# A macaron block on one core: attention taken by query halves in a planned order, with the mask added in VectorE's maximum pass

## Chip, cores and metric

One core of a Trainium2 chip. The metric is the device time of one execution in microseconds, the median of the runs. Engine names are as in the profile: PE is TensorE, PEld its loading of weights, DVE VectorE, ACT ScalarE, POOL GpSimd, SP the queue that issues DMAs.

## What is computed

The input is one sequence of 1024 rows and 512 columns in fp32. Three residual steps follow one another: half a feed-forward block, causal attention with 32 heads of 16 columns and a rotary embedding, and the same feed-forward block again with the same weights. Those are given as 4-bit codes with a scale for every 64.

```python
x = x + 0.5 * ffn(layernorm(x))
x = x + attn(layernorm(x))
x = x + 0.5 * ffn(layernorm(x))

def attn(hs):
    q, k, v = split(hs @ qkv_w + qkv_b)          # (1024, 512) each, 32 heads of 16
    q, k = rope(q), rope(k)
    scores = q @ k.T / 4 + (1 - tril(ones)) * -66504.0
    return softmax(scores) @ v @ out_w + out_b

def ffn(x):                                      # M = 1792
    return (silu(x @ Wg.T) * (x @ Wu.T)) @ Wd.T  # Wg, Wu, Wd = NF4_CODE[codes] * absmax
```

## The kernel before

The rows are eight query tiles of 128 (`ST` = 8), in two halves of four (`HT` = 4); the 512 columns are four chunks (`KT` = 4). Nearly every fp32 product is done in three matmuls on a high and a low part of each operand (`xT_hi`, `xT_lo`; `wqkv[0]`, `wqkv[1]`), and accumulates in PSUM, which has eight banks of 512 fp32 columns. Each engine runs its own list of instructions in order, and the engines wait for one another by semaphores.

**Start, first feed-forward block.** ScalarE, VectorE and GpSimd decode the weights, PE multiplies, and the split weights are written to DRAM, from where the second block reads them again. At its end the rows of the second half get their layer norm: VectorE makes statistics and moments (L909, L912), GpSimd the inverse deviation (L569), VectorE the normalised tile (`normalize`, L921), PE turns it (`norm_turn`), ScalarE and VectorE take the high and the low part (L701, L927).

**Projections.** `QKV_PLAN` lists 16 units of q or k (`qk`) and eight value tiles (`v`). A unit goes from PSUM through ScalarE (bias, L762) to the rotary work of VectorE: a shuffle, a product with the sines and a sum (L1017, L1023, L1030); GpSimd makes the product with the cosines (L613). Its high and low parts go through three buffers (`qk_hi`, `qk_lo`) to DRAM rows (`qk_rows`, issued by SP at L484 and L486). `take_v` (L1035) moves a value tile with its bias.

**Stacks.** A head group is four heads (`GROUPS` = 8, `GH` = 4). `load_stack` (L460) reads its q and k rows back in twelve DMAs into one of three pairs of buffers, `stack_q` and `stack_k`: 48 partitions hold the three products of high and low parts, and two more a row of ones (`load_ones`, L465) against the negated row maximum in two parts (`load_max_rows`, L474). One matmul of 50 rows then gives the scores less their maximum.

**Maxima.** `score_max` multiplies 48 rows of a query tile with the keys up to its diagonal (L1344, `MAX_TILES`: 48 head tiles of up to 512 columns in 40 items) in the three side banks 5 to 7. On the diagonal two small bf16 matmuls (L1348, L1350, from `mask_rows` and `ident_rows`) add the mask. `take_max` (L1043) reduces each with one instruction of VectorE into `maxima`; `negate_max` (L1057, L1062, L1065) joins, negates and splits them, `turn_max_rows` turns them in four matmuls for each query half, ScalarE copies them, and SP issues four small DMAs to the stack.

**Steps.** `PV_STEPS` are twelve pairs of a query half and a key tile: four for the lower half, eight for the upper. In a step PE makes the scores of four heads in two pairs (L1399, banks 0 to 3), ScalarE the exponentials (L805), GpSimd clears what lies over the diagonal (L638), and PE multiplies with the values, extended by columns of ones that give the denominators (`v_ext`, L1414, bank 4). At the end of a half `take_ctx` copies bank 4, PE turns it (L1424), VectorE inverts the denominators (L1102) and multiplies (L1104) into `ctx_nat`.

**Order.** `group_plan` writes the order of PE around these steps: the first group's maxima go beside the last projections (`leading`), those of group g + 1 between the steps of group g, in proportion to their columns. VectorE's list is the same order (`ATTEND`). SP's is written by hand. The first stack is loaded in two parts as its rows come out, and stacks 1 and 2 when the projections are done.

```python
plan += [("score", g, n, 0)] + side[:a] + [("score", g, n, 1)] + side[a:b]
```

**After attention.** Tile by tile PE turns the context (L1431), multiplies it with the split output weights (L1273 to L1275), VectorE adds to the residual, and the tiles are normalised for the second feed-forward block. This has 14 pairs of gate and up units (L1200 to L1202) in two query halves, each with a weight load of 1 MB for both halves, and then the products with the down weights (L1217 to L1219) in seven units for either half; the upper half comes first.

## Time and profile before

| | |
|---|---|
| median of 3 runs | 1015.85 us (1006.29 to 1017.7) |
| profiled execution | 1004.95 us |
| its span | 1003.2 us |
| mean granted TensorE clock in it | 0.950 |
| TensorE busy | 878.3 us, 88% of the span |
| VectorE busy | 636.5 us, 63% |
| ScalarE busy | 436.4 us, 43% |
| GpSimd busy | 292.3 us, 29% |

The span runs from the first to the last instruction of the profiled execution; the time of that execution is the device's own and includes a little more. A busy share is a mean over stages of quite different limits, so the share of 88% says nothing of where TensorE waits: the rows below are taken stage by stage. A clock of 1.00 in a row of windows is 2.4 GHz, and 0.50 would be 1.2 GHz all through.

### The profile page before, as it was taken

The page shows a single profiled execution, that of the slowest core. Times are in us where ns is not written, and L with a number is a line of the kernel's source. Part 1 is how long each engine was busy: PE and PEld are TensorE (multiplying, and loading weights), DVE is VectorE, ACT ScalarE, POOL GpSimd, SP SyncE. Part 2 cuts the span into 40 slices and gives each one's busy share as a digit, 9 for nine tenths or more (in the row PEclk, how much of TensorE's full clock was granted, in tenths as well). Part 3 has the DMA queues.
Part 4 walks back from the last instruction along what each step waited for, and adds up shares of the span by engine and source line. Part 5 has one row for each costly group of instructions (what it writes and reads, how often), then busy time and mean ns, then how long its engine had stood idle before and what let it go on. Part 6 is the DMA issues. An engine that isn't in the chain of part 4 may idle for free.

```text
span 1003.2 us, 13587 instructions
## 1 busy us (share of the span) xinstructions
PE 878.3 (88%) x4938; PEld 638.6 (64%) x4938; DVE 636.5 (63%) x841; ACT 436.4 (43%) x548; POOL 292.3 (29%) x293
## 2 busy tenths in 40 slices
PE   1649999996678989986899999999898999999997
PEld 1437777775466868754455455554377888888885
DVE  6888999999993668765688888888055111112131
ACT  4548666666561413221466666666822011011120
POOL 5445545456663026640042333212200000000000
PEclk9979999998788999985799999999989999999999
DMA  6213333333224824339242355220020232233555
GB/s 161 90 64 126 125 125 125 125 125 105 89 100 178 310 83 160 107 114 118 56 63 31 38 66 66 40 28 2 2 84 1 95 115 84 86 123 105 190 196 181
DMA packets 38529, 102.38 MB, mean 102 GB/s; under 512 B 12479, under 2 KB 16447, under 8 KB 31295
## 3 DMA queue, kind: packets, MB, share of 16 engines
q1 hardware_dynamic: 38476, 101.69, 35.9%
q8 instruction: 32, 0.52, 0.2%
q14 instruction: 21, 0.16, 0.1%
HBM read 68.63 MB, written 32.65 MB: 101 GB/s over the span
## 4 chain that ended last, share of the span: by engine, by line
PE 57%; DVE 20%; issue 9%; ACT 7%; DMA 4%; POOL 1%; SPq 1%; DVEq 1%; ACTq 0%; POOLq 0%
PE ps L1414 6%; PE ps L1344 6%; PE ps L1200 6%; PE ps L1202 5%; PE ps L1201 5%; PE ps L1217 4%; PE ps L1219 4%; PE ps L1218 4%; ACT lines L660 4%; PE ps L1399 4%; DVE lines L884 3%; DVE maxima L1043 3%; DVE lines L868 2%; DVE t_neg L860 2%; DMA stack_q<-max_rows 2%
## 5 line engine op out<-in xcount | busy, mean ns | idle before, releaser
L1043 DVE TENSOR_REDUCE maxima<-ps 128x1 f32<-128x512 f32 (+3 forms) x320 | 186.2, 631 | 54.1 <-PE ps L1350 36.0
L1200 PE MATMUL ps<-xT_hi,wT 128*128 128x512 f32 x448 | 178.8, 399 | 25.6 <-DVE hid L897 19.8
L805 ACT ACTIVATE probs<-ps 128x1024 f32<-128x1024 f32 (+1 forms) x192 | 148.8, 810 | 107.5 <-PE ps L1399 105.5
L1202 PE MATMUL ps<-xT_lo,wT 128*128 128x512 f32 x448 | 175.6, 392 | 0.0
L1201 PE MATMUL ps<-xT_hi,wT 128*128 128x512 f32 x448 | 175.5, 392 | 0.0
L1344 PE MATMUL ps<-stack_k,stack_q 48*128 48x512 f32 (+3 forms) x384 | 125.7, 411 | 3.1 <-DVE maxima L1043 1.0
L897 DVE TENSOR_TENSOR hid<-silu_g,ps 128x512 f32 (+1 forms) x56 | 38.2, 682 | 126.6 <-PE ps L1202 126.6
L1200 PEld LDWEIGHTS ps<-xT_hi,wT 128*128 128x128 f32 x448 | 84.6, 189 | 51.2 <-DVE hid L897 14.2
L1217 PE MATMUL ps<-wT,hs 128*128 128x512 f32 x224 | 93.3, 417 | 25.9 <-POOL hs L365 16.4
L638 POOL TENSOR_SCALAR_AFFINE_SELECT probs<-probs 128x256 f32<-128x256 f32 x128 | 52.2, 408 | 213.1 <-ACT probs L805 210.2
L1399 PE MATMUL ps<-stack_q,stack_k 50*128 50x512 f32 (+3 forms) x384 | 98.3, 416 | 10.6 <-DMA stack_q<-max_rows 9.2
L1344 PEld LDWEIGHTS ps<-stack_k,stack_q 48*128 48x128 f32 x384 | 63.7, 195 | 59.5 <-DVE maxima L1043 48.9
L660 ACT ACTIVATE lines<-t_neg 128x1024 f32<-128x1024 bf16 x63 | 64.1, 1049 | 76.7 <-DVE t_neg L860 76.7
L1202 PEld LDWEIGHTS ps<-xT_lo,wT 128*128 128x128 f32 x448 | 84.7, 189 | 18.2
L1201 PEld LDWEIGHTS ps<-xT_hi,wT 128*128 128x128 f32 x448 | 84.8, 189 | 16.8
L660 ACT ACTIVATE lines<-t_code 128x1024 f32<-128x1024 bf16 x84 | 86.1, 1050 | 12.3 <-POOL t_code L533 11.3
L1218 PE MATMUL ps<-wT,hs 128*128 128x512 f32 x224 | 91.1, 407 | 0.0
L1219 PE MATMUL ps<-wT,hs 128*128 128x512 f32 x224 | 90.9, 406 | 0.0
L691 ACT ACTIVATE silu_g<-ps 128x512 f32<-128x512 f32 x56 | 33.0, 590 | 127.5 <-PE ps L1202 127.5
L1414 PE MATMUL ps<-probs,v_ext 128*32 128x512 f32 (+3 forms) x768 | 83.7, 509 | 1.2 <-POOL probs L638 0.9
L1399 PEld LDWEIGHTS ps<-stack_q,stack_k 50*128 50x128 f32 x384 | 51.7, 189 | 36.6 <-ACT probs L805 18.6
L539 POOL TENSOR_TENSOR w_scaled<-lines 128x1024 f32<-128x1024 f32 x21 | 50.2, 2389 | 70.2 <-DVE lines L884 63.9
(108 smaller groups left out, 1413.2 us busy)
## 6 DMA issues: line engine op xcount, KB each, us to landing
wT<-weights_split SPq DMA_DIRECT2D x35, 1024.0 KB, 4.8
weights_split<-wT SPq DMA_DIRECT2D x21, 1024.0 KB, 4.9
stack_q<-qk_rows SPq DMA_DIRECT2D x42, 128.0 KB
stack_k<-qk_rows SPq DMA_DIRECT2D x42, 128.0 KB
qk_rows<-qk_hi SPq DMA_DIRECT2D x16, 256.0 KB, 2.0
qk_rows<-qk_lo SPq DMA_DIRECT2D x16, 256.0 KB, 2.0
codes<-in_L_ffn_gate_q SPq DMA_DIRECT2D x14, 256.0 KB, 4.5
codes<-in_L_ffn_up_q SPq DMA_DIRECT2D x14, 256.0 KB, 4.7
```

The costliest lines, as they stand in the source:

```text
L660: act.activation(lines[:, LINE_SLOT[name], :], src[:, u, :], ACT.Copy, bias=b, scale=a).then_inc(lines_ready, 1)
L805: act.activation(probs[step % 3][pair][:, :, c:HALF], ps[:, 2 * pair:2 * pair + 2, c:HALF], ACT.Exp, scale=float(D) ** -0.5).then_inc(exp_ ...
L1043: dve.tensor_reduce(maxima[:, c // BANK, st, heads[0]:heads[-1] + 1:2], ps[:, side_bank(item), 0:len(heads) * width].rearrange("p (j n) -> ...
L1200: pe.matmul(bank, w[0], xT_hi[:, kt, cols], start=kt == 0, stop=False)
L1201: pe.matmul(bank, w[1], xT_hi[:, kt, cols], start=False, stop=False)
L1202: ins = pe.matmul(bank, w[0], xT_lo[:, kt, cols], start=False, stop=kt == KT - 1)
L1217: pe.matmul(bank, a[0], w[0], start=first and j == 0, stop=False)
L1218: pe.matmul(bank, a[1], w[0], start=False, stop=False)
L1219: ins = pe.matmul(bank, a[0], w[1], start=False, stop=last and j == 1)
L1344: ins = pe.matmul(ps[:, bank, end - width:end], stack_q[g % 3][rows, a, st * P:(st + 1) * P], stack_k[g % 3][rows, a, c:c + width], start= ...
L1399: ins = pe.matmul(ps[:, 2 * pair + j, c:HALF], stack_k[g % 3][rows, pair, kt * P:(kt + 1) * P], stack_q[g % 3][rows, pair, half * HALF + c ...
L1414: ins = pe.matmul(ps[32 * j:32 * (j + 1), PV_BANK, c:HALF], v_ext[:, kt, GH * g + j, :], probs[step % 3][j // 2][:, j % 2, c:HALF], start= ...
```

## The change

The work of attention is cut into sixteen periods, `PERIODS`: a period is a query half with a head group. The eight periods of the lower half (queries 0 to 511) come first, then the eight of the upper. Each has its own stack: six buffers for the lower half, whose keys end at 512, and three for the upper (`STACKS`).

The order of all engines from the projections to the middle of the second feed-forward block comes from `middle_orders`. It holds a table of costs for each item, what the item needs, and the queues ("streams") in which items of a kind stand, and lets every engine take the item that can start first, PE by the rank of the stream. What it writes (`ORDERS`, one list for each engine) is then run through by each engine in place of the written order. Side banks are in two rings: "low", banks 0 to 3, for projections, "side", banks 5 to 7, for all else.

Further parts of the change:

- `mask_wide`, 0 and on its last 128 columns the causal mask, is added by VectorE: `tensor_tensor_reduce` (L1234) reads the tile and the mask, writes the sum back to PSUM and the maximum to one column of `row_top`. It takes one head at a time. In the upper half it starts from the maximum of the keys below 512 (`low_top`, L1226, an unmasked reduction for each head). The mask matmuls, `mask_rows`, `ident_rows`, `ident_bf16`, `causal_mask` and eight copies of rows fall away.
- The maxima of a period are turned by one transposition (L1488) to 32 rows, go out to DRAM in one DMA (L659) and back into the stack in two (L666).
- `EARLY` = 3: the stacks of periods 0, 1 and 2 are loaded beside the projections, later ones after the last. SP's queue is in the planner's order; it stands there with 0.6 or 0.8 us for a load of twelve DMAs, and 3.5 to land.
- q and k rows go out through two buffers instead of three.
- The output weights are read and split, and the bias is added to the residual (GpSimd), after the last lower period. The lower half's output projection stands beside the upper periods.
- The second feed-forward block has buffers of its own (`xT2_hi`, `hid2`, ...). The first three gate units of the lower half (`PRELUDE` = 3) stand in the planned part; then come units 3 to 13 for both halves, units 0 to 2 for the upper, and the down units, lower half first. There are 31 weight loads instead of 28.

```diff
-        PV_STEPS = [(half, kt) for half in range(2) for kt in range((half + 1) * HT)]
+        PERIODS = [(half, g) for half in range(2) for g in range(GROUPS)]
+        STEPS = [(p, kt) for p, (half, g) in enumerate(PERIODS) for kt in range((half + 1) * HT)]
+        PRELUDE = 3
+        EARLY = 3
+        RING_SIZE = {"low": 4, "side": 3}
...
+        def middle_orders():
...
+                free = [("score", p - len(STACKS[half]), PERIODS[p][0] * HT + HT - 1, 1)] if turn else projected if p >= EARLY else []
+                add("sp", f"load{half}", ("load", p), 0.6 + 0.2 * half, rows + free, landing=3.5)
+                for k, (st, c, width, heads) in enumerate(MAX_TILES[half]):
+                    columns = len(heads) * width
+                    masked = c + width == (st + 1) * P
+                    takers["max", p, k] = ("take_max", p, k)
+                    add("pe", "max", ("max", p, k), 0.06 + columns * 0.00045, [("load", p)], [("max", p, k)], rows=heads[0] % 2)
+                    add("dve", "max", ("take_max", p, k), 0.07 * (len(heads) if masked else 1) + columns * 0.00104, [("max", p, k)])
...
+                add("sp", "rows", ("rows_out", p), 0.1, [("take_rows", p)], landing=2.2)
+                add("sp", "rows", ("rows_in", p), 0.2, [("rows_out", p)], landing=2.2)
...
+            LAG, SOON = 0.07, 0.03
...
-                dve.tensor_reduce(maxima[:, c // BANK, st, heads[0]:heads[-1] + 1:2],
-                                  ps[:, side_bank(item), 0:len(heads) * width].rearrange("p (j n) -> p j n", n=width),
-                                  AX.X, ALU.max).then_inc(side_taken["dve"], 1)
...
+                        if c > 0:
+                            least = low_top[:, p % 2, st % HT, j:j + 1]
+                            dve.wait_ge(*taken(("max", p, MAX_TILES[half].index((st, 0, BANK, [j])))))
+                        ins = dve.tensor_tensor_reduce(tile, tile, mask_wide[:, BANK - width:BANK], 1.0, least, ALU.add, ALU.max,
+                                                       top[:, j:j + 1])
...
-                    if diagonal:
-                        pe.matmul(ps[:, bank, end - P:end], ident_rows[half_rows, 0, :], mask_rows[half_rows, 0, :],
-                                  start=False, stop=False, tile_position=(jj * SLOT, 0))
-                        ins = pe.matmul(ps[:, bank, end - SLOT:end], ident_rows[half_rows, 1, :],
-                                        mask_rows[half_rows, 1, SLOT:P], start=False, stop=True,
-                                        tile_position=(jj * SLOT, 0))
...
+                if kind == "ones":
+                    half, b, _ = stack_of(at_item[0])
+                    if at_item[0] >= EARLY:
+                        sp.wait_ge(side_ready, max(ready_count(("qk", QK_UNITS - 1)), ready_count(("v", ST - 1))))
...
+                if kind == "load":
+                    p = at_item[0]
+                    g = PERIODS[p][1]
+                    half, b, turn = stack_of(p)
+                    if turn:
+                        sp.wait_ge(scored, 2 * LAST_STEP[p - len(STACKS[half])] + 2)
...
+                    if kt == 0 and pair == 0:
+                        pe.wait_ge(max_rows_in, 32 * (p + 1))
```

**SP's queue from the last rows of the projections.** First before the change: `qk_rows` are the rows of q and k in DRAM, `stack_q1` and `stack_k1` the buffers of head group 1, `max_rows` the negated maxima.

```order
L484 DMA qk_rows<-qk_hi0_76 128x512
L486 DMA qk_rows<-qk_lo0_79 128x512
L465 DMA stack_k1_87<-one_rows 2x2048 x2
L460 DMA stack_q1_84<-qk_rows 16x2x1024
L460 DMA stack_k1_87<-qk_rows 16x2x1024
...
L460 DMA stack_k1_87<-qk_rows 16x2x1024
L474 DMA stack_q0_83<-max_rows 2x512 x4
L465 DMA stack_k2_88<-one_rows 2x2048 x2
L460 DMA stack_q2_85<-qk_rows 16x2x1024
...
L500 DMA raw_wo_93<-in_L0_attn_out_w 128x4x512
L474 DMA stack_q0_83<-max_rows 2x512 x4
L474 DMA stack_q1_84<-max_rows 2x512 x8
```

The rows of maxima of the first group stood behind one stack, and those of the second half and of group 1 behind a second. Now, from the last row DMA: the first digit behind `stack_q` or `stack_k` is the query half, the second the buffer. Between the pieces shown stand the rest of each stack's twelve loads; ahead of this piece stand the loads of `stack_q03` to `stack_q05`, with a wait for the last projection before them.

```order
L628 DMA qk_rows<-qk_lo1_80 128x512
L653 DMA stack_q00_82<-qk_rows 16x2x512
L653 DMA stack_k00_91<-qk_rows 16x2x512
...
L653 DMA stack_q10_88<-qk_rows 16x2x512
L653 DMA stack_k10_97<-qk_rows 16x2x1024
...
L635 DMA stack_k11_98<-one_rows 2x2048 x2
L653 DMA stack_q11_89<-qk_rows 16x2x512
L653 DMA stack_k11_98<-qk_rows 16x2x1024
...
L635 DMA stack_k12_99<-one_rows 2x2048 x2
L653 DMA stack_q12_90<-qk_rows 16x2x512
L653 DMA stack_k12_99<-qk_rows 16x2x1024
...
L659 DMA max_row_parts<-max_rows 32x128
L653 DMA stack_q01_83<-qk_rows 16x2x512
L653 DMA stack_k01_92<-qk_rows 16x2x512
```

After the last row DMA stand five loads of twelve DMAs each, for stacks 00, 10, 11, 12 and 01, with the ones of two of them. The `L659` row is the first hop of period 3's maxima. Its second hop stands a little further on:

```order
L653 DMA stack_q01_83<-qk_rows 16x2x512
L653 DMA stack_k01_92<-qk_rows 16x2x512
L666 DMA stack_q03_85<-max_row_parts 2x2x512 x2
L659 DMA max_row_parts<-max_rows 32x128
L666 DMA stack_q04_86<-max_row_parts 2x2x512 x2
```

The second hop (`L666`) of period 3 stands behind the whole load of `stack_q01` and `stack_k01`, and from there on the hops of the periods follow one another.

**VectorE, maxima of a head group's upper queries.** Before the change, in the steady state: `maxima` takes the reductions, `ctx_nat` the context.

```order
L1043 TENSOR_REDUCE maxima<-ps 128x2 x2
L1043 TENSOR_REDUCE maxima<-ps 128x1 x4
L1102 RECIPROCAL inv_den<-ps 128x16
L1104 TENSOR_TENSOR ctx_nat<-ps,inv_den 128x4x64
L1043 TENSOR_REDUCE maxima<-ps 128x2 x2
L1043 TENSOR_REDUCE maxima<-ps 128x1 x16
L1057 TENSOR_TENSOR row_max<-maxima 128x16
L1062 TENSOR_SCALAR neg_max<-row_max 128x16
L1065 SCALAR_TENSOR_TENSOR neg_max<-row_max,neg_max 128x16
```

After the change, at the end of one upper period and the start of the next (`ISA ps,row_top<-ps,mask_wide,low_top` is the pass of L1234 for one head, `ISA row_top 128x1` its second instruction):

```order
L1245 TENSOR_SCALAR neg_max<-row_top 128x4x4
L1247 SCALAR_TENSOR_TENSOR neg_max<-row_top,neg_max 128x4x4
L1253 RECIPROCAL inv_den<-ps 128x16
L1255 TENSOR_TENSOR ctx_nat_107<-ps,inv_den 128x4x64
L1226 TENSOR_REDUCE low_top<-ps 128x1 x4
L1234 ISA ps,row_top<-ps,mask_wide,low_top 128x128
L1234 ISA row_top 128x1
L1234 ISA ps,row_top<-ps,mask_wide,low_top 128x128
...
L1226 TENSOR_REDUCE low_top<-ps 128x1 x4
L1234 ISA ps,row_top<-ps,mask_wide,low_top 128x256
L1234 ISA row_top 128x1
```

A reduction of a tile on the diagonal has become one pass for each head with a second instruction of one column, and the step that joined the two maxima (L1057) is gone.

**PE, the last step of a head group's half.** Before the change: L1414 are probabilities times values, L1424 a turn of the context, L1399 scores, L1344 a maximum's product and L1348 and L1350 the mask.

```order
L1414 MATMUL ps<-probs_97,v_ext 32x512 x2
L1344 MATMUL ps<-stack_k_87,stack_q_84 128x512
L1399 MATMUL ps<-stack_q_83,stack_k_86 128x512 x2
L1344 MATMUL ps<-stack_k_87,stack_q_84 128x512
L1424 MATMUL ps<-ident,ctxT 128x128 x4
L1399 MATMUL ps<-stack_q_83,stack_k_86 128x512 x2
L1344 MATMUL ps<-stack_k_87,stack_q_84 128x256
L1348 MATMUL ps<-mask_rows,ident_rows 128x128
L1350 MATMUL ps<-mask_rows,ident_rows 128x64
L1344 MATMUL ps<-stack_k_87,stack_q_84 128x256
```

After the change, at the end of a lower period (L1407 are maxima, L1504 scores, L1523 probabilities times values, L1532 the turn of the context, L1488 that of the maxima):

```order
L1532 MATMUL ps<-ident,ctxT 128x128 x4
L1407 MATMUL ps<-stack_k_92,stack_q_83 128x128 x4
L1504 MATMUL ps<-stack_q_86,stack_k_95 128x256 x2
L1504 MATMUL ps<-stack_q_86,stack_k_95 128x128 x2
L1523 MATMUL ps<-probs_104,v_ext 32x384 x2
L1523 MATMUL ps<-probs_105,v_ext 32x384 x2
L1488 MATMUL ps<-ident,neg_max 32x128
L1407 MATMUL ps<-stack_k_92,stack_q_83 128x256 x4
L1407 MATMUL ps<-stack_k_92,stack_q_83 128x384
L1504 MATMUL ps<-stack_q_86,stack_k_95 128x128 x2
L1504 MATMUL ps<-stack_q_87,stack_k_96 128x512 x2
L1523 MATMUL ps<-probs_100,v_ext 32x256 x2
```

The mask's matmuls are gone from between the maxima, those of another period's stack stand beside the scores, and the turn of the maxima is a single matmul.

## Rows read from the trace of the kernel before

**Rows 1.** Head of the page and part 1: busy us, share, instructions of each engine
```profile
span 1003.2 us, 13587 instructions
...
PE 878.3 (88%) x4938; PEld 638.6 (64%) x4938; DVE 636.5 (63%) x841; ACT 436.4 (43%) x548; POOL 292.3 (29%) x293
```

**Rows 2.** Windows: start:end, us, busy us (x) of PE, PEld, DVE, ACT, POOL, PEclk, DMA, GB/s
```profile
361.40:451.20 89.80, 81.47 (x381) 63.12 (x379) 68.42 (x114) 24.17 (x38) 49.81 (x40) 0.94 0.33 112
451.20:486.00 34.80, 24.55 (x146) 13.91 (x146) 20.08 (x38) 6.00 (x9) 3.28 (x8) 0.66 0.89 124
520.00:682.50 162.50, 153.92 (x1406) 84.91 (x1402) 133.17 (x249) 105.90 (x141) 49.97 (x97) 1.00 0.37 46
...
729.00:772.80 43.80, 39.42 (x185) 31.96 (x183) 26.03 (x49) 9.62 (x17) 4.03 (x12) 0.88 0.13 49
772.80:998.00 225.20, 223.96 (x984) 184.49 (x984) 38.48 (x46) 30.77 (x41) 0.00 (x0) 1.00 0.36 126
```

**Rows 3.** Timeline of PE, a group's maxima: start, us, line, operation
```profile
593.26 0.23 PE L1348 MATMUL ps<-mask_rows,ident_rows 64*128 64x128 bf16 x1
...
593.35 0.44 PE L1344 MATMUL ps<-stack_k,stack_q 48*128 48x256 f32 x2
```

**Rows 4.** Timelines of VectorE and GpSimd, 366 to 370 and 593 to 601
```profile
366.71 0.36 DVE L912 BATCH_NORM_AGGREGATE moments<-stats 128x2 f32<-128x6 f32 x4
...
367.77 0.69 DVE L1023 TENSOR_TENSOR turned<-turned,sinT 128x512 f32<-128x512 f32 x1
...
369.38 0.20 POOL L569 TENSOR_TENSOR rstd<-rstd_tmp 128x4 f32<-128x4 f32 x1
...
593.27 0.25 DVE L1102 RECIPROCAL inv_den<-ps 128x16 f32<-128x16 f32 x1
593.56 0.42 DVE L1104 TENSOR_TENSOR ctx_nat<-ps,inv_den 128x256 f32<-128x256 f32 x1
...
595.66 2.95 DVE L1043 TENSOR_REDUCE maxima<-ps 128x1 f32<-128x512 f32 x5 [0.48 <-PE ps L1344]
599.05 1.49 DVE L1043 TENSOR_REDUCE maxima<-ps 128x1 f32<-128x384 f32 x3 [0.44 <-PE ps L1350]
```

**Rows 5.** Groups of VectorE, 361 to 452: operation xcount, busy us, mean ns, idle before
```profile
L1030 DVE TENSOR_TENSOR turned<-turned,by_cos 128x512 f32<-128x512 f32 x16 | 18.8, 1178 | 1.8 <-POOL by_cos L613 1.7
L1023 DVE TENSOR_TENSOR turned<-turned,sinT 128x512 f32<-128x512 f32 x16 | 14.2, 886 | 0.0
L1017 DVE STREAM_SHUFFLE turned<-biased 128x512 f32<-128x512 f32 x16 | 11.8, 739 | 0.0
...
L1035 DVE TENSOR_TENSOR v_ext<-ps,v_bias 128x512 f32<-128x512 f32 x8 | 5.4, 686 | 10.3 <-PE ps L1312 10.1
...
L912 DVE BATCH_NORM_AGGREGATE moments<-stats 128x2 f32<-128x6 f32 x4 | 0.4, 152 | 0.0
...
L1062 DVE TENSOR_SCALAR neg_max<-maxima 128x16 fp32r<-128x16 f32 x1 | 0.2, 176 | 0.0
```

**Rows 6.** Timeline of SP's queue: the twelve loads of one stack, first and last
```profile
384.10 0.33 SPq L460 DMA_DIRECT2D stack_q<-qk_rows  x1
...
389.14 0.42 SPq L460 DMA_DIRECT2D stack_k<-qk_rows  x1
```

**Rows 7.** Chain of waits, 474 to 486: start, us, what
```profile
475.10 10.54 DMA stack_q<-max_rows
```

**Rows 8.** Windows: 14 us in which a full stack is loaded
```profile
514.00:528.00 14.00, 12.45 (x115) 6.82 (x114) 11.58 (x21) 8.99 (x13) 6.74 (x10) 1.00 0.93 115
```

**Rows 9.** Timeline of PE: last probabilities times values, a turn, the last matmul
```profile
721.94 1.06 PE L1414 MATMUL ps<-probs,v_ext 128*32 128x512 f32 x8
...
739.44 0.60 PE L1431 MATMUL ps<-ident,ctx_nat 128*128 128x128 f32 x4
...
997.61 0.39 PE L1219 MATMUL ps<-wT,hs 128*128 128x512 f32 x1
```

**Rows 10.** Timeline of ScalarE: exponentials of the last group
```profile
717.54 5.40 ACT L805 ACTIVATE probs<-ps 128x1024 f32<-128x1024 f32 x6 [0.36 <-PE ps L1399]
```

1227 lines of the change are left out of this document (668 added, 559 removed).

## The prediction, as it was put on record

> **What bounds the kernel now.** I read the page's head first (one core, 1003.2 us, TensorE busy 88%, VectorE 63%) [rows 1], then cut the span into stretches by what TensorE does [rows 2]. The projections take 361.4 to 451.2. In 451.2 to 486 TensorE is busy 24.6 of 34.8 us at a granted clock of 0.66, so partly at 1.2 GHz. From 520 to 682.5 five head groups run in a steady state of 162.5 / 5 = 32.5 us each, TensorE busy 95% and VectorE 82%. 682.5 to 729 drains the last groups, 729 to 772.8 is the output projection with the norms at a clock of 0.88, and then come 225.2 us of feed-forward with TensorE busy 99%. Three things can be won: TensorE's time in the steady groups, the holes of 451 to 486, and the serial piece 729 to 772.8. The first 361.4 us and the matmuls of the feed-forward stay as they are; eight small copies that fall away at the start lie beside the first loads and are worth nothing.
>
> **Masks.** On TensorE each masked head costs two small matmuls. The first starts at 593.26, the next tile's matmul at 593.35 [rows 3]: 0.09 us for the pair, 32 pairs a group, 3 us. The turning of the maxima falls from two sets of four matmuls to two single ones, some 1.5 us. TensorE's need falls from 0.95 x 32.5 = 31 us a group to about 26.
>
> On VectorE a reduction of 512 columns takes 2.95 / 5 = 0.59 us, one of 384 columns some 0.47, (1.49 - 0.55) / 2 [rows 4]; by the same step 256 columns are 0.34 and 128 columns 0.21. The masked pass isn't in this trace, nor is the second instruction (an output of one column) that the order shows behind each. I take the columns as those of a reduction, and the second instruction as the step between two small aggregations, (0.36 - 0.15) / 3 = 0.07 us [rows 4, 5]; where the running maximum is read as a scalar, I add 0.06. Bounds: 0, if it hides under the next pass, and 0.25, the reciprocal of 16 columns [rows 4]; the aggregations are the nearest row, since they too write a column or two. A low period (a head group over queries 0 to 511) then costs 4 x (0.21 + 0.34 + 0.47 + 0.59) + 16 x 0.07 = 7.6 us, a high one 16 x 0.59 + 6.4 + 16 x 0.13 = 17.9; with 0.55 for each negation (two instructions of 0.18 [rows 5], and as much again for the wait for the last maximum) and 0.67 for each context (0.25 + 0.42 [rows 4]) the two make 28.0 us a group. That is more than TensorE's 26: VectorE becomes what bounds attention, at 28 us instead of 32.5. A rule of the Trainium skill speaks against the change here (VectorE: DVE Perf Modes, The TRN2 errata): a pass that reads PSUM pays 120 cycles of 0.96 GHz ahead of its columns, 0.66 us for 512. The trace has 0.59, so the sum keeps 0.59; by the rule the 384 passes would be 27 us dearer.
>
> **Projections, to 453.** VectorE now waits first for the inverse deviation, ready at 369.6 [rows 4]. Behind it stand four norm tiles of two passes and eight value tiles of one, 16 x 0.69 = 11.0 us, the rotary work of 16 units (18.8 + 14.2 + 11.8 = 44.8) [rows 5], the maxima of periods 0 to 2 (3 x 7.6 = 22.8) and three negations (1.7): 80.3 us. With 3 us of waiting for the first stack this is 453, against 451.2 before. Two buffers instead of three for rows on their way out cost nothing as long as VectorE's queue is this full; the loads ahead of them in SP's queue hold them up by some 10 us, and with that cover gone it would be 5 us.
>
> **The load burst, to 505.** Each stack is 12 DMAs, and SP needs (389.14 - 384.10) / 11 = 0.46 us for each [rows 6], so 5.5 us a stack and 0.6 for its ones; the planner's table has 0.6 to 0.8 us for a load. Seven stacks may go only once the projections are done, and all of them (3, 4, 5, 6, 8, 9, 10) stand in SP's queue ahead of the maxima rows of period 3, whose two hops have load 7 between them. From 453: loads 3 to 5 with their ones until 471.4, ones 8 and the last two row DMAs 472.7, load 6 478.2, loads 8 to 10 with ones 495.9. The first hop of rows 3 lands at some 499, load 7 issues until 501.7, the second hop lands near 505. That such small rows wait behind stack data this trace shows: 10.54 us for rows of maxima [rows 7]. The scores of period 3 are wanted after the maxima of periods 3, 4 and the first of 5: load 3 is in at 461, then 20.8 us of VectorE, 482. TensorE's queue is in order, with all later maxima and scores behind the wait, so VectorE, ScalarE and GpSimd run dry as well: 23 us, 482 to 505.
>
> **Periods 3 to 13, to 696.** VectorE's work from there: the rest of period 5 (4.3), periods 6 and 7 (15.2), periods 8 to 15 (8 x 17.9 = 143.2), ten negations (5.5), ten contexts (6.7), one projected tile (2.0): 177 us, 682. The stacks of periods 12 to 15 are reloaded only when the scores of three periods earlier are through, and their first maxima stand 5 to 7.4 us behind that. A full stack of 1.5 MB kept all DMA engines busy for 13.6 us of the 14 at 115 GB/s [rows 8]; the 1.15 MB of a high one is 10.2 us by that, and 7.5 if the issue alone sets it (5.5, and 2 to land). I take 8.0, since half of its DMAs have the half-width form of rows 6, which kept up with the issue: waits of 0.6, 3, 1 and 3, 8 us. For queues that fall out of step with the plan, and TensorE at 1.2 GHz for some us after each stand [rows 2], 6 us: 696.
>
> GpSimd's split of the output weights and its bias additions (18 us) lie between the selections of period 7 and those of period 8, whose first is 20 us away; gone that cover, they would hold TensorE for as long as they last.
>
> **Periods 14 and 15, to 734.** No maxima are left. Scores 8.3 us, probabilities times values 13.8 (1.0 for 512 columns), three projected tiles of 12 x 0.228 (223.96 / 984 [rows 2]) + 0.65 = 3.4 each, four norm turns of four 2.6 (0.60 each), small turns 1.5 [rows 9]: 36.4, with waits 38. ScalarE's exponentials, 5.40 / 6 = 0.90 [rows 10], are 14.3 us a period and stay under it.
>
> **Tail and feed-forward.** Three gate units (72 matmuls, 16.4), four projected tiles (13.6), five turns (3.2): 33.2, with the chain through the second inverse deviation 35: 769. The other 25 gate units and 14 down units are 936 matmuls, 213.0 us, and 1.2 us of waiting as in the last row of rows 2: 983.2. Now 17 weight loads in a row have to keep a beat of 5.4 us instead of 14, which I cost at nothing, since the DMA share there is 0.36. From the last matmul's end (998.0) to the end of the span are 5.2 us [rows 9]: 988.4.
>
> The profiled execution took 1004.95 us for a span of 1003.2; the same 1.75 gives 990.2, 1.5% less. The median of the three runs, 1015.85, lies 10.9 above it; I put half of that on top, 996.
>
> **Rivals.** (1) The plan holds: the DMAs keep out of the way. The half-width loads of rows 6 speak for it in the high periods; SP's 0.46 us speaks against it in the burst. Without both waits the span is 988.4 - 23 - 8 = 957, on the runs' footing 965. (2) The masked pass is dear, and the kernel slower: each pass costs 0.25 us (the reciprocal) and not 0.07 beyond its columns, 256 times on the engine that now bounds: + 46 us, 1034 in span, 1042 on the runs' footing. It is slower by over 1% from + 0.12 us a pass on. For it: VectorE's passes over SBUF went from 0.69 to 1.18 us beside GpSimd [rows 4, 5], and the masked pass reads its mask from SBUF. Against: the value tiles, which read PSUM and SBUF in the same stretch, kept 0.69 [rows 5]. (3) The reloads take the 13.6 us of rows 8: waits of 30 instead of 8 us, 1010 in span, 1018 on the runs' footing, no change.
>
> **How the numbers follow.** My forecast 0.45 (its own range 978 to 1014), plan holds 0.20, dear pass 0.20, slow reloads 0.15. A change within 1% can't be told from none here. Of the forecast three fifths lie more than 1% under (0.27) and the rest within; rival 1 adds 0.20: faster 0.47. Within 1%: 0.17 of the forecast and 0.08 of rival 3, 0.25. Slower: rival 2, 0.07 of rival 3 and the rest of the forecast, 0.28. The range leaves out the lower half of rival 1 and the upper half of rival 2: 957 to 1038.
>
> **What would show it.** Right: SP issues loads for 43 us without a pause after the last value projection; TensorE stands some 20 us behind the third period, released by the rows' DMA; VectorE is busy over 90% and TensorE near 90% in the high periods; the masked pass of 512 columns takes about 0.6 us, its companion under 0.1; four short waits for stacks; first gate near 734. Wrong: no stand there (rival 1); a companion of 0.2 us or a pass over 0.75 (rival 2); waits of 8 us for stacks (rival 3); no waiting of TensorE for VectorE in the high periods.

## The result, and the profile after

| | before | after |
|---|---|---|
| median of the runs | 1011.07 us (4 runs) | 1072.67 us (4 runs, 1070.78 to 1078.95) |
| ratio to before | | 1.0617, 95% interval 1.0524 to 1.0709 |
| span of the profiled execution | 1003.2 us | 1069.5 us |

The changed kernel is 6.2% slower, 62 us; 996 had been forecast, with a range up to 1038. Executions of one kernel differ by some per cent, at a lower mean clock where they are longer, and so each ratio and interval, here and in the experiments, leaves out those that stand clear above the others, while the medians are of all. The head of its page, beside [rows 1]:

```profile
span 1069.5 us, 12850 instructions
...
PE 903.3 (84%) x4314; PEld 618.9 (58%) x4314; DVE 647.6 (61%) x1153; ACT 427.6 (40%) x548; POOL 288.6 (27%) x292
```

The windows of the changed kernel, cut where its work changes (start:end, us, busy us of PE, PEld, DVE, ACT, POOL, PEclk, DMA share, GB/s), beside [rows 2]:

```profile
364.00:466.60 102.60, 94.65 (x356) 65.15 (x354) 74.44 (x191) 22.97 (x39) 47.58 (x38) 0.88 0.29 97
466.60:504.80 38.20, 33.11 (x176) 16.16 (x176) 21.19 (x85) 18.34 (x28) 12.79 (x26) 0.55 0.59 136
504.80:536.30 31.50, 0.80 (x4) 0.51 (x5) 1.97 (x10) 0.65 (x2) 0.41 (x1) 0.51 0.97 112
536.30:572.00 35.70, 35.70 (x193) 17.60 (x197) 22.97 (x91) 17.32 (x28) 8.43 (x21) 0.52 0.02 4
572.00:775.40 203.40, 173.74 (x1022) 76.44 (x1015) 151.71 (x419) 99.59 (x136) 44.16 (x83) 0.86 0.26 47
775.40:816.10 40.70, 38.44 (x253) 18.17 (x251) 12.81 (x26) 26.47 (x38) 8.42 (x22) 0.96 0.01 2
816.10:1064.30 248.20, 245.73 (x1097) 200.89 (x1092) 52.36 (x73) 37.91 (x52) 2.00 (x6) 1.00 0.36 127
```

They are the projections; the first scores; a stand in which TensorE does nothing; lower periods; the rest of the maxima; the last two periods; the feed-forward with the tail. Three things strike the eye. TensorE stood for 31.5 us in one piece. The clock column, 1.00 in the steady groups before, is 0.55, 0.51 and 0.52 from 466.6 to 572, and 0.86 after that. And the last row is as it should be. What TensorE waited for between 460 and 800 (engine, what it waited for, us in total, times, longest):

```profile
PE ps L1407 <- ACT max_rows L947: 28.0, 1, 28.0
PE ps L1407 <- DMA stack_k<-qk_rows: 25.4, 5, 6.4
```

The first is the stand: ScalarE's copy of the next maxima waited for `max_rows` to leave, and the chain of waits shows why that took so long. Of the second, 2.1 us are a wait for a lower stack at 474.8; the other four, 5.0, 5.9, 5.9 and 6.4 us, are for reloaded stacks of the upper periods, 23.3 us together.

```profile
517.59 14.75 DMA max_row_parts<-max_rows
532.63 3.62 DMA stack_q<-max_row_parts
```

A DMA of 16 KB took 14.75 us to land. SP's queue ahead of it (start, us, line, what):

```profile
468.98 0.33 SPq L653 DMA_DIRECT2D stack_q<-qk_rows  x1
...
517.06 0.42 SPq L653 DMA_DIRECT2D stack_k<-qk_rows  x1
517.59 0.87 SPq L659 DMA_DIRECT2D max_row_parts<-max_rows  x1
```

SP issued loads from 469.0 to 517.5 with hardly a pause. And since the transfers of the upper stacks (DMA share 0.97 in the window of the stand) had fallen behind their issue, the rows then waited for those as well.

Of a reload of an upper stack, first and last issue and the landing, in SP's timeline and the chain:

```profile
680.63 0.31 SPq L653 DMA_DIRECT2D stack_q<-qk_rows  x1
...
686.00 0.42 SPq L653 DMA_DIRECT2D stack_k<-qk_rows  x1
```

```profile
686.00 5.64 DMA stack_k<-qk_rows
```

11.0 us from 680.63 to 691.64, as with the other three (11.0 to 11.3).

VectorE's passes in an upper period (timeline: start, us, line, operation):

```profile
768.90 0.62 DVE L1234 CUSTOM_DVE_ANT_0 ps<-ps,mask_wide,low_top 128x384 f32<-128x384 f32 x1
769.44 0.14 DVE L1234 DVE_READ_ACCUMULATOR2_ANT row_top<- 128x1 f32 x1
769.44 0.62 DVE L1234 CUSTOM_DVE_ANT_0 ps<-ps,mask_wide,low_top 128x384 f32<-128x384 f32 x1
...
769.98 2.63 DVE L1226 TENSOR_REDUCE low_top<-ps 128x1 f32<-128x512 f32 x4
...
772.52 0.75 DVE L1234 CUSTOM_DVE_ANT_0 ps<-ps,mask_wide,low_top 128x512 f32<-128x512 f32 x1
773.19 0.14 DVE L1234 DVE_READ_ACCUMULATOR2_ANT row_top<- 128x1 f32 x1
773.19 0.75 DVE L1234 CUSTOM_DVE_ANT_0 ps<-ps,mask_wide,low_top 128x512 f32<-128x512 f32 x1
```

A masked pass of 384 columns is followed by the next after 0.54 us, one of 512 after 0.67. The second instruction takes 0.14 us, but the next pass starts with it, so it costs nothing. The four plain reductions of 512 take (772.52 - 769.98) / 4 = 0.64 each.

### The profile page after: what moved, and what is told of

Read it like the earlier page. It is cut to its first block, busy times and chain, and to the rows that moved or that the text cites. A ratio compares the mean times of both kernels' runs of the same rounds, so it can differ in the third digit from the quotient of the medians.

```text
span 1069.5 us, 12850 instructions
## 1 busy us (share of the span) xinstructions
PE 903.3 (84%) x4314; PEld 618.9 (58%) x4314; DVE 647.6 (61%) x1153; ACT 427.6 (40%) x548; POOL 288.6 (27%) x292
## 4 chain that ended last, share of the span: by engine, by line
PE 53%; DVE 18%; issue 9%; ACT 6%; DMA 6%; SPq 5%; POOL 2%; DVEq 1%; ACTq 0%; POOLq 0%
PE ps L1407 7%; PE ps L1523 7%; PE ps L1422 5%; PE ps L1424 5%; PE ps L1423 5%; SPq L653 5%; ACT lines L806 4%; PE ps L1504 4%; DVE lines L1020 3%; DMA stack_k<-qk_rows 3%; DVE t_neg L996 2%; PE ps L1439 2%; PE ps L1441 2%; PE ps L1440 2%; DVE lines L1004 2%
## 5 line engine op out<-in xcount | busy, mean ns | idle before, releaser
L1407 PE MATMUL ps<-stack_k,stack_q 48*128 48x512 f32 (+3 forms) x384 | 130.6, 488 | 62.0 <-DMA stack_k<-qk_rows 29.4
L1407 PEld LDWEIGHTS ps<-stack_k,stack_q 48*128 48x128 f32 x384 | 61.1, 221 | 149.7 <-DVE row_top L1234 34.9
L1504 PE MATMUL ps<-stack_q,stack_k 50*128 50x512 f32 (+3 forms) x384 | 95.9, 446 | 9.1 <-DVE v_ext L1200 3.3
L1226 DVE TENSOR_REDUCE low_top<-ps 128x1 f32<-128x512 f32 x128 | 81.7, 683 | 33.5 <-PE ps L1407 32.9
L1523 PE MATMUL ps<-probs,v_ext 128*32 128x512 f32 (+3 forms) x768 | 99.9, 604 | 1.2 <-ACT ctxT L965 0.7
L1234 DVE CUSTOM_DVE_ANT_0 ps<-ps,mask_wide 128x128 f32<-128x128 f32 (+3 forms) x128 | 59.5, 517 | 64.4 <-PE ps L1407 64.3
L1163 DVE TENSOR_TENSOR hid<-silu,ps 128x512 f32<-128x512 f32 x28 | 19.2, 686 | 117.5 <-PE ps L1424 117.5
L1424 PE MATMUL ps<-xT_lo,wT 128*128 128x512 f32 x224 | 87.3, 390 | 0.0
L1504 PEld LDWEIGHTS ps<-stack_q,stack_k 50*128 50x128 f32 x384 | 54.2, 231 | 29.2 <-ACT probs L958 16.5
L1338 PE MATMUL ps<-wT,hs 128*128 128x512 f32 x112 | 48.5, 433 | 24.7 <-POOL hs L526 16.4
L1234 DVE CUSTOM_DVE_ANT_0 ps<-ps,mask_wide,low_top 128x128 f32<-128x128 f32 (+3 forms) x128 | 64.0, 553 | 5.3 <-PE ps L1407 5.0
L850 ACT ACTIVATE silu<-ps 128x512 f32<-128x512 f32 x28 | 16.7, 598 | 126.0 <-PE ps L1424 125.9
```

Of the source, the lines that this page charges most:

```text
L1234: ins = dve.tensor_tensor_reduce(tile, tile, mask_wide[:, BANK - width:BANK], 1.0, least, ALU.add, ALU.max, top[:, j:j + 1])
L1407: ins = pe.matmul(ps[:, side_bank(("max", p, k)), h * width:(h + 1) * width], q[rows, j // 2, st % HT * P:(st % HT + 1) * P], kk[rows, j / ...
L1424: ins = pe.matmul(bank, a[0], xT2_lo[half][:, kt, :], start=False, stop=kt == KT - 1)
L1504: ins = pe.matmul(ps[:, 2 * pair + j, c:HALF], stack_k[half][b][rows, pair, kt * P:(kt + 1) * P], stack_q[half][b][rows, pair, c:HALF], st ...
L1523: ins = pe.matmul(ps[32 * j:32 * (j + 1), PV_BANK, c:HALF], v_ext[:, kt, GH * g + j, :], probs_of(step)[j // 2][:, j % 2, c:HALF], start=k ...
```

## The experiments

Times are medians; the ratio is to the kernel before on the same chip, with its 95% interval. In e4 five upper periods are computed on a stack of earlier heads, so its result is wrong, and only its time is of use.

| run | us | before | ratio |
|---|---|---|---|
| e1 rows first | 1056.35 | 1014.58 | 1.041 (1.031 to 1.052) |
| e2 fill of 48 rows | 1093.79 | 1014.58 | 1.081 (1.069 to 1.093) |
| e3 no mask | 1064.76 | 1014.58 | 1.049 (1.038 to 1.059) |
| e4 no reload | 1038.46 | 1014.58 | 1.026 (1.018 to 1.034) |
| e5 one pause, on before | 1053.37 | 1016.05 | 1.028 (1.015 to 1.041) |
| e6 five pauses, on before | 1079.61 | 1016.05 | 1.057 (1.044 to 1.069) |
| e7 late maxima | 1062.00 | 1016.05 | 1.041 (1.027 to 1.055) |
| e8 four buffers | 1030.10 | 1016.05 | 1.015 (1.010 to 1.021) |
| e9 fill of full rows | 1071.93 | 1014.73 | 1.060 (1.049 to 1.072) |
| e10 four buffers, filled | 1027.54 | 1014.73 | 1.016 (1.006 to 1.026) |
| e11 five pauses, filled | 1046.97 | 1014.14 | 1.032 (1.024 to 1.041) |
| e12 before, filled | 1018.14 | 1014.14 | 1.000 (0.993 to 1.006) |
| e13 lower fill of 512 | 1059.61 | 1023.82 | 1.034 (1.024 to 1.044) |
| e14 lower fill of 256 | 1057.86 | 1023.82 | 1.032 (1.018 to 1.046) |

**e1.** The rows of maxima ahead of the loads:

```diff
+                late = [("rows_in", 3 + max(0, p - 8))] if 7 <= p <= 10 else []
-                add("sp", f"load{half}", ("load", p), 0.6 + 0.2 * half, rows + free, landing=3.5)
+                add("sp", f"load{half}", ("load", p), 0.6 + 0.2 * half, rows + free + late, landing=3.5)
```

> Only the planner's rule for SP's queue is changed: load 7 and the loads of periods 8, 9, 10 wait for the rows of maxima of periods 3, 3, 4, 5. Theory A (the burst ahead of the rows of period 3 makes TensorE stand from 504.8 to 536.3, and the half clock until 572 is a consequence): the stand shrinks from 31 to under 10 us and the kernel comes out 22 to 40 us under the changed kernel (1032 to 1050). Rival B (VectorE's masked passes bound this stretch, the stand only shows it): no change beyond 1%, since VectorE's work is the same. Rival C (the same bytes must be moved anyway and the wait comes back at the loads of periods 8 to 10): under 10 us gained, with waits of TensorE for stacks 8, 9 or 10 in its place.

```profile
PE ps L1408 <- DMA stack_k<-qk_rows: 20.4, 5, 5.9
PE ps L1408 <- ACT max_rows L948: 11.1, 1, 11.1
```

The one long wait went from 28.0 to 11.1 us, and the ratio from 1.062 to 1.041, some 20 us: theory A a little under its lower edge. Rival B is out, and rival C too, since the waits for stack data, 20.4 us, are no longer than before (25.4). What is missing of the gain may lie in the clock: in the profiled execution one stretch ran at half speed that hadn't in the changed kernel.

```profile
670.00:720.00 50.00, 46.49 (x200) 20.08 (x196) 29.38 (x81) 19.00 (x24) 4.47 (x11) 0.50 0.18 25
```

**e3.** The masked pass alone:

```diff
-                        ins = dve.tensor_tensor_reduce(tile, tile, mask_wide[:, BANK - width:BANK], 1.0, least, ALU.add, ALU.max,
-                                                       top[:, j:j + 1])
+                        ins = dve.tensor_reduce(top[:, j:j + 1], tile, AX.X, ALU.max)
```

> Each masked pass is replaced by a plain maximum reduction of the same tile; the mask and the start from the lower maximum are left out. By the trace of the changed kernel a pass of 256 columns comes every 0.405 us and one of 384 every 0.54, against 0.34 and 0.47 of a reduction, so some 0.07 us in 256 passes, 18 us of VectorE. Theory A: VectorE isn't what bounds while TensorE waits for data or runs at half clock; 0 to 8 us gained. Rival B (the masked pass is the dear part): 18 us or more gained, up to 30.

1.049 against 1.062; the intervals overlap (1.038 to 1.059 and 1.052 to 1.071). Some 13 us, between the two theories, and less than the runs of this one kernel differ by (1054 to 1077). The far ends of the two intervals are some 33 us apart, so the masked pass doesn't explain the whole 62.

**e4.** The reloads without their data:

```diff
-                    for r in range(3):
+                    for r in range(0 if half and turn else 3):
```

> The loads of periods 11 to 15 move no data (the periods are computed on the stack that is in their buffer; SP's wait for the scores of three periods earlier stays), so the five waits of TensorE for stack data, 25.4 us together, go. Theory A: 25 us gained by the waits, and some 10 to 25 more by the clock, which was 0.66 to 0.90 in the ten microseconds after each (1023 to 1048). Rival B (VectorE bounds the upper periods, and the waits lie beside its work): under 10 us gained. The share of VectorE from 640 to 770 tells: over 0.9 by A, unchanged (0.65 to 0.7) by neither.

```profile
590.00:640.00 50.00, 49.44 (x202) 21.28 (x201) 36.71 (x100) 22.66 (x28) 19.10 (x23) 0.59 0.12 44
640.00:740.00 100.00, 95.67 (x638) 41.66 (x638) 90.25 (x247) 62.03 (x84) 16.17 (x40) 1.00 0.01 3
```

1.026 against 1.062: 36 us for waits of 23.3 (19 to 53 by the far ends of the intervals, so this run alone doesn't show that more than the length is paid). From 640 to 740 the clock is 1.00 all through, VectorE is busy 90% and TensorE 96%: near the steady state that the prediction had described, without its waits. Rival B is out. But from 590 to 640 the clock was 0.59, although TensorE was busy 99% and waited for no DMA: these waits are not all that lowers it.

Do waits cost more than their length? The next runs measured that by itself.

**e5 and e6.** The kernel before, where nothing of the change is, with waits of TensorE put in. Each is a chain of small DMAs, issued by SP after the scores of step 7 (`groups` and `K`: [3] and 14, or [2, 3, 4, 5, 6] and 3):

```diff
+                if g in groups:
+                    sp.wait_ge(scored, 2 * (NPV * g + 8))
+                    for k in range(K):
+                        sp.dma_start(pause_rows, one_rows[0][:, 0:64]).then_inc(paused, 16)
+                        sp.wait_ge(paused, 16 * (groups.index(g) * K + k + 1))
...
+                    if g in groups and (n, pair) == (8, 0):
+                        pe.wait_ge(paused, 16 * K * (groups.index(g) + 1))
```

> The kernel before, with one stand of TensorE made on purpose: in head group 3, ahead of the scores of step 8, it waits for a chain of 14 small DMAs of SP, each issued when the one before has landed; nothing else is changed. The length T of the stand is read from the trace (some 14 x 2 = 28 us). Theory A1 (a stand costs its length and the half clock after it): the kernel is slower by T and 10 to 20 us more, 38 to 48 us over the kernel before, with a granted clock of 0.50 for some 30 us behind the stand. Rival A2 (only the length counts): slower by T alone, within 5 us.

> As the run with one stand, but five short ones, in head groups 2 to 6, of 3 small DMAs each (some 6 us each, T = 30 in all). Theory A1: each is followed by a stretch at half clock of 10 us or more, and the kernel is slower by T and 25 to 60 us more, so more than with one stand of the same total length. Rival A2: slower by T alone, less what the buffers between the engines take up, 15 to 30 us.

```profile
PE ps L1408 <- DMA pause_rows<-one_rows: 22.0, 1, 22.0
```

```profile
PE ps L1408 <- DMA pause_rows<-one_rows: 11.5, 5, 2.8
```

```profile
500.00:800.00 300.00, 281.97 (x1802) 142.80 (x1794) 170.30 (x314) 137.13 (x183) 60.38 (x122) 0.66 0.22 28
526.00:544.00 18.00, 18.00 (x89) 8.46 (x88) 9.03 (x16) 7.11 (x8) 1.27 (x1) 0.50 0.24 28
```

One wait of 22.0 us costs 29 us by the ratio (15 to 42), less than the 38 to 48 of A1, and so leaves open by itself whether more than its length is paid. Five waits of 11.5 us together, half as long, cost 58 us (45 to 70). In the profiled execution of e6 the clock was 0.66 from 500 to 800, where [rows 2] have 1.00: behind the first pause, 2.6 us up to 580.0, it was 0.50 until 635. Theory A1 holds, and A2 is out: with the length alone the five would have cost less than the one.

Two things limit this. The mean clock was 0.856 in this execution and up to 0.886 in the other five of e6, so 0.66 is more than the usual loss; but all six lie under the kernel before, 0.93 to 0.952 in eleven of 13. And the second row lies ahead of the first pause: there the clock fell behind a wait of 1.5 us for the maxima, and such waits, up to 1.5 us, don't lower it in the profiled execution of the kernel before. So the clock can fall without a pause too, in one execution and not in the next; what decides it no run here shows.

**e2 and e9.** Can the clock be held? Matmuls whose result is overwritten stand ahead of the waits; in e2 64 of 48 rows at the long stand and 24 at each reload, in e9 8 of full rows at each reload. First the edit of e2 at a reload, then that of e9:

```diff
+                if k == 0 and turn and half:
+                    wait_side_bank(("max", p, 0))
+                    _, ob, _ = stack_of(p - 1)
+                    for _ in range(24):
+                        pe.matmul(ps[:, side_bank(("max", p, 0)), :], stack_q[1][ob][0:KA, 0, 0:P],
+                                  stack_k[1][ob][0:KA, 0, 0:BANK], start=True, stop=True, tile_position=(0, 0))
```

```diff
+                if k == 0 and turn and half:
+                    wait_side_bank(("max", p, 0))
+                    for _ in range(8):
+                        pe.matmul(ps[:, side_bank(("max", p, 0)), :], ident[:, :], v_ext[:, 0, 0:16, :].rearrange("p h d -> p (h d)"), start=True, stop=True)
```

> 64 matmuls of 512 columns stand in TensorE's queue where it stood at 504.8, and 24 ahead of the wait for each reloaded upper stack; their results are overwritten, all else is as in the changed kernel. The waits stay; only TensorE's activity in them is new. Theory A1 (the clock is part of the price: 0.50 from 536 to 572 and in parts of 600 to 770): the clock after each wait is 1.00 and the kernel is 15 to 40 us faster (1033 to 1058). Rival A2 (the waits alone are the price; at half clock TensorE still keeps up with VectorE): within 5 us of 1073, or up to 10 slower where the filling matmuls overrun a wait.

> As the changed kernel, but ahead of the wait for each of the five reloaded upper stacks TensorE has 8 matmuls of 128 rows by 128 columns of weights and 512 columns of data (the identity by values), whose results are overwritten. The earlier fill was of 48 rows, and the clock fell to 0.50 under it although TensorE was busy all the time. Theory A3 (what holds the clock is how much of the array works, not that TensorE is busy): under this fill the granted clock stays at 1.00 through the waits and after them, and the kernel is 5 to 20 us faster than the changed kernel, though the fill takes 6 to 7 us at each wait of 5. Rival A4 (any wait of another engine, or the load itself, lowers the clock, whatever TensorE does): the clock falls to 0.50 behind each wait as before and the kernel is 0 to 15 us slower.

Windows of 2 us around a reload, first e2, then e9:

```profile
654.00:656.00 2.00, 2.00 (x10) 1.66 (x11) 1.70 (x6) 2.00 (x3) 0.00 (x0) 1.00 1.10 131
656.00:658.00 2.00, 2.00 (x9) 1.56 (x8) 0.00 (x0) 0.16 (x1) 0.00 (x0) 0.74 0.88 101
658.00:660.00 2.00, 2.00 (x7) 1.50 (x6) 0.00 (x0) 0.00 (x0) 0.00 (x0) 0.50 0.04 5
```

```profile
662.00:664.00 2.00, 2.00 (x5) 0.97 (x6) 1.32 (x6) 1.76 (x2) 0.00 (x0) 1.00 1.04 116
664.00:666.00 2.00, 2.00 (x6) 0.87 (x5) 0.00 (x0) 0.00 (x0) 0.00 (x0) 1.00 0.74 85
```

```profile
640.00:750.00 110.00, 107.12 (x585) 46.20 (x584) 75.24 (x207) 53.12 (x71) 12.97 (x32) 1.00 0.30 44
```

In both TensorE is busy all the time. Under matmuls of 48 rows the clock falls to 0.50 while they run, here, at two more reloads and under the 64 at the long stand; at the remaining two reloads it stayed at 1.00 under them (5.9 and 5.7 us of matmuls), and behind the last of these it fell. Under full rows it stays at 1.00 at all four reloads that TensorE had waited for, from 640 to 750. So A3 is shown for the clock and A4 is out. In time neither theory of e2 came true: it was no quicker than the changed kernel but 19 us slower by the ratio (1.081 against 1.062; the intervals overlap a little). Nor did e9 move, where A3 had said 5 to 20 us faster (1.060 against 1.062). An estimate fits that: five fills of 7.1 us stand where there were waits of 23.3 us, 12 us more, and the clock missing from 640 to 770 in the changed kernel was worth some 14 us at most.

**e11.** The five pauses again, with 4 matmuls of full rows ahead of each:

```diff
+                    if g in [2, 3, 4, 5, 6] and (n, pair) == (8, 0):
+                        for _ in range(4):
+                            pe.matmul(ps[:, 0, :], ident[:, :], v_ext[:, 0, 0:16, :].rearrange("p h d -> p (h d)"), start=True, stop=True)
```

> The kernel before with the same five stands of TensorE (three chained small DMAs each, as in the run with five pauses, which came out 57 us over the kernel before for 11.5 us of waiting), but with 4 matmuls of full rows (128 by 128 by 512 columns, 3.5 us) in TensorE's queue ahead of each wait. The waits themselves stay. Theory A3 (most of the 57 us is the half clock that a stand leaves behind, and a full array holds the clock): the clock stays at 1.00 behind the stands and the kernel is 10 to 25 us over the kernel before. Rival A4 (the price is the wait and its consequences in the queues, and the clock is a companion): 50 to 75 us over it, since the fill is added.

```profile
564.03 3.70 PE L1406 MATMUL ps<-v_ext,ident 128*128 128x512 f32 x8
```

```profile
500.00:800.00 300.00, 281.54 (x2142) 156.00 (x2141) 193.61 (x362) 161.67 (x222) 70.12 (x148) 0.94 0.24 35
```

The clock is 0.94 instead of 0.66, and the ratio falls from 1.057 to 1.032, two intervals that don't overlap, although TensorE has 20 matmuls more to do, 20.7 us (four fills of 3.70 and one of 5.85, at half clock). By their mean clocks the executions part as well: 0.921 to 0.945 here, 0.856 to 0.886 in e6. The fills cover the waits, of which none is left. The 33 us over the kernel before (24 to 42), more than A3's 10 to 25 and less than A4's 50 to 75, are the fills' own time and a stretch at 0.50 (628 to 645) that no pause had called up. This is the clearest of the runs. Of the 58 us of e6 the fill gave back 25 net, so 46 with its own 20.7; less the 11.5 us of waits that it covered, some 34 us are left for the clock, by this rough estimate more than half.

**e12.** The kernel before with such a fill at its own two waits (4 ahead of the scores of the first group, 2 ahead of those of its upper half):

```diff
+                    if g == 0 and (n, pair) in ((0, 0), (4, 0)):
...
+                        for _ in range(2 if n else 4):
+                            pe.matmul(ps[:, 0 if n else PV_BANK, :], ident[:, :], v_ext[:, 0, 0:16, :].rearrange("p h d -> p (h d)"), start=True, stop=True)
```

> The kernel before with 4 such matmuls ahead of its own wait for the rows of maxima of the first group (6.75 us, 462.5 to 469.2) and 2 ahead of that for the second half (2.5 us, 483 to 485.7); nothing else is changed. The clock was at 0.50 from 457 to 480 and from 487 to 493. Theory A3: it comes back earlier, and the kernel is 3 to 10 us faster than the kernel before (998 to 1008). Rival: at half clock already when the fill begins, the fill takes 7 us and the clock comes back no earlier; within 4 us of the kernel before.

```profile
470.00:480.00 10.00, 9.68 (x95) 5.86 (x94) 7.46 (x15) 5.80 (x9) 3.28 (x8) 1.00 1.03 130
480.00:500.00 20.00, 15.75 (x89) 7.85 (x87) 7.99 (x15) 7.19 (x9) 0.00 (x0) 0.66 0.14 43
```

The clock came back earlier, but fell again from 480 to 500; 0.9996 (0.993 to 1.006) is no difference. The gain of 3 to 10 us that A3 had forecast isn't there; what 6 matmuls in one place gain is less than this measurement can tell.

**e7.** The first stack loads at 5.6 us in the planner's table:

```diff
+                add("sp", f"load{half}", ("load", p), 0.6 + 0.2 * half if p >= EARLY else 5.6, rows + free, landing=3.5)
```

> The planner gives 5.6 us of SP (its measured issue) to each of the first three stack loads instead of 0.6; all else is the changed kernel. TensorE's wait of 3 to 4 us for the first stack in 390 to 400 goes, and with it the half clock of 397 to 413 by theory A1: the last projection ends some 10 us earlier (457 instead of 466.6) and the kernel is 5 to 12 us faster. Rival B2 (the chain of ScalarE, VectorE and GpSimd through two buffers, 4.6 us a unit, sets the end of the projections): the end stays at 464 to 467 and the time within 4 us, whatever the clock does there.

```profile
400.00:430.00 30.00, 30.00 (x71) 16.59 (x71) 18.53 (x65) 3.47 (x6) 7.67 (x6) 0.54 0.36 115
```

```profile
400.00:430.00 30.00, 30.00 (x114) 17.31 (x113) 26.76 (x93) 5.81 (x10) 10.86 (x9) 0.99 0.39 130
```

The wait for the first stack (4.0 us) went; one of 1.8 us for VectorE took its place, the clock fell all the same, a little later, and the last projection still ended at 464, as rival B2 had said. But in e1 (second row), whose order is that of the changed kernel up to there and which had the wait for the stack (4.6 us), the clock was back at once, and it ended at 458.2, against 465.3 in the changed kernel. So about 7 of the 13.6 us by which the projections were late are the clock's, by one execution of each. The ratio, 1.041, overlaps with that of the changed kernel (1.027 to 1.055 and 1.052 to 1.071), so a gain isn't shown.

**e8.** Everything that was found against waits: a fourth buffer for upper stacks (q at 168 KiB, k at 0, loaded once the output weights are split), honest costs, rows ahead of loads, GpSimd's products reordered.

```diff
-        STACKS = ((0, 8, 16, 28, 36, 44), (116, 128, 140))
+        STACKS = ((0, 8, 16, 28, 36, 44), (116, 128, 140, 168))
...
+                late = [("rows_in", p - 2)] if 5 <= p <= 7 else [("rows_in", p - 3)] if 8 <= p <= 10 else []
+                add("sp", f"load{half}", ("load", p), 5.6, rows + free + late, landing=2.7 + 2.9 * half)
...
+                    + ([("cos", i + 1)] if i + 1 < QK_UNITS else []))
```

> A version made to keep TensorE from standing: a fourth buffer for upper stacks (each of periods 12 to 15 is then loaded a period earlier), the planner's costs of loads as measured (5.6 us of SP, 2.7 or 5.6 to land), rows of maxima ahead of stack loads in the low periods, and the cosine product of the next unit ahead of GpSimd's low part. Theory A: the four waits for reloaded stacks (23 us) and their half clock go (-45 as in the run without reloads moved data would say 34), and 16 from the rows: 1015 to 1030, about level with the kernel before. Rival B (SP's 5.6 us for each of eight loads in the low periods, 45 us and more for 6 periods of 8 us, is itself the bound): a new series of short waits in periods 3 to 8 with half clock, 1030 to 1055.

```profile
460.00:620.00 160.00, 148.02 (x684) 70.12 (x684) 98.67 (x329) 61.54 (x96) 48.80 (x90) 0.54 0.41 76
620.00:730.00 110.00, 105.45 (x702) 45.40 (x695) 97.53 (x272) 73.08 (x98) 16.15 (x40) 0.97 0.24 35
```

What TensorE waited for longest between 463 and 700:

```profile
PE ps L1510 <- DVE v_ext L1206: 6.8, 1, 6.8
PE ps L1510 <- ACT probs L964: 2.5, 5, 0.7
```

The length of a period, from one negation of maxima to the next, here and in e4 (VectorE's timeline):

```profile
665.71 0.18 DVE L1251 TENSOR_SCALAR neg_max<-row_top 128x16 fp32r<-128x16 f32 x1
...
686.36 0.18 DVE L1251 TENSOR_SCALAR neg_max<-row_top 128x16 fp32r<-128x16 f32 x1
```

```profile
552.19 0.18 DVE L1245 TENSOR_SCALAR neg_max<-row_top 128x16 fp32r<-128x16 f32 x1
...
562.27 0.18 DVE L1245 TENSOR_SCALAR neg_max<-row_top 128x16 fp32r<-128x16 f32 x1
```

And the window of that period in e4:

```profile
552.19:562.27 10.08, 10.00 (x73) 4.73 (x69) 8.36 (x37) 5.86 (x10) 3.21 (x9) 0.84 0.02 5
```

The upper periods are now as planned: clock 0.97, no wait for stacks, one period in 20.6 us. (In e4 a lower one took 10.1, at a clock of 0.84.) In the lower half the clock was 0.54 from 460 to 620. 1030 us, 1.5% over the kernel before: at the upper edge of theory A and at rival B's lower edge. But the series of short waits that rival B named isn't there: TensorE was busy 148.0 of those 160 us, more than half of the rest is one wait for the last value tile, and the list has none for a stack or for rows of maxima.

**e10, e13, e14.** The same with fills of full rows: 8 in the wait for the last value tile; or one of 512, or of 256 columns, ahead of the first scores of each lower step (`FC`):

```diff
+                        for _ in range(8):
+                            pe.matmul(ps[:, PV_BANK, :], ident[:, :], mask_wide[:, :], start=True, stop=True)
                         for item in RINGS["low"][-4:]:
...
+                    if half == 0 and pair == 0:
+                        pe.matmul(ps[:, 0, 0:FC], ident[:, :], mask_wide[:, 0:FC], start=True, stop=True)
```

> The version with four upper buffers, with 8 such matmuls of full rows (the identity by the mask) in the 6.8 us in which TensorE waits for the last value tile, 455.7 to 462.7, ahead of the first scores. Theory A3: the clock, which fell to 0.50 in that wait and stayed there until 494, stays at 1.00 through the wait; periods 0 to 2 then take 15 us less and the kernel comes to 1010 to 1020, at or under the kernel before. Rival A4: clock and time as without the fill, 1025 to 1035. A third way (A5: the low periods' own matmuls, of 48 rows and 32 columns, are too little to hold the clock): it stays at 1.00 in the wait and falls a few us after the scores begin.

> The version with four upper buffers, with one matmul of full rows (128 by 128 by 512 columns, 0.89 us at full clock, its result overwritten) ahead of the first pair of scores in each of the 32 lower steps; 28 us of added work for TensorE at full clock. Theory A5 (the lower periods' matmuls of 48 rows, 50 rows and 32 columns leave the array so empty that the half clock, once there, stays: 0.54 from 460 to 620): with the fill the clock is 0.8 or more there, and the kernel gains up to 30 us in spite of the fill, 1000 to 1025. Rival A6 (the emptiness isn't what keeps it low; it is the many short waits for rows and stacks): the clock stays near 0.54 and the kernel is 25 to 55 us slower, since the fill runs at half clock.

> As the run with a fill of 512 columns, but of 256 (0.45 us each, 14 us in all). Theory A5: a clock between those without and with the larger fill, 0.6 to 0.9 from 460 to 620, 1005 to 1030. Rival A6: 0.54, and 12 to 28 us slower than without the fill.

```profile
460.00:620.00 160.00, 139.28 (x638) 57.40 (x637) 79.56 (x271) 54.37 (x86) 38.17 (x75) 0.76 0.31 67
```

```profile
460.00:620.00 160.00, 143.41 (x652) 65.95 (x654) 80.27 (x276) 57.27 (x88) 42.05 (x79) 0.63 0.32 67
```

```profile
468.00:476.00 8.00, 8.00 (x24) 4.07 (x22) 6.48 (x7) 2.49 (x3) 5.22 (x4) 1.00 0.29 101
484.00:492.00 8.00, 8.00 (x48) 3.39 (x44) 1.69 (x10) 4.92 (x7) 2.55 (x7) 0.50 0.49 156
```

In e10 the clock stayed at 1.00 through the fill and fell at 481, when the first scores had begun, behind two waits of 0.9 and 1.0 us for exponentials: as A5 says, though these waits are a rival cause, and with no gain in time (1.016). In the profiled executions the clock of the lower half was 0.54 without fill in the steps, 0.63 with 256 columns and 0.76 with 512, in the order that A5 gives. Over all executions only the larger fill stands apart: mean clocks of 0.909 to 0.932 in e13, against 0.891 to 0.911 in e8 and 0.892 to 0.907 in e14.

The time doesn't follow: the ratio rises from 1.015 to 1.032 and 1.034. The context of the last lower period was copied at 578.5 in e8, at 605.1 in e14 and at 611.2 in e13, 27 and 33 us later for 14 and 28 us of fill. TensorE waits for no stack there either. The fill stands behind the wait for the last exponentials and ahead of the next scores, so each of the 32 delays the exponentials that follow; that is a reading of the order and wasn't tested. Neither theory is whole here: why a higher clock gave nothing back in these periods stays open.

## Why the prediction was wrong, by its own steps

From the forecast span of 988.4 to the measured 1069.5 are 81 us. The step that failed is the term for periods 3 to 13, 191 us: its four reload waits were put at 8 us and came to 23.3, and the half clock, with the queues out of step, was put at 6 us in the whole sum, where the windows have TensorE at 0.50 for long stretches from 400 to 755.

- **Projections, 453: they ended at 466.6, 13.6 late** (TensorE's last product of them at 465.3). The wait for the first stack was as forecast, 4.0 us instead of 3. The clock of 0.50 from 400 to 413 behind it was in no term, and made some 7 us by the comparison with e1. The other 6 or so stay open.
- **The load burst, 23 us to 505: the cause was right, the size too small, the path partly another.** SP issued without a pause, and the rows of maxima stood behind it. But TensorE stood 28.0 us at a product for later maxima, whose place in ScalarE's queue the first hop held up, and only 2.8 us more at the scores, for the second hop. The stand came later (504.8; TensorE ran at 0.55 from 466.6) and lasted 31.5 us: 9.2 and 8.5 us more. Its end was 31.3 us late. 13.6 of them are the projections, 8 the issue (51.0 us from their end to the first hop, instead of 42.9), and 12 the first hop: it took 14.75 us, [rows 7] had shown 10.54 for such rows, and the sum gave it some 3. What followed was 2 us shorter.
- **Periods 3 to 13, 191 us: they took 239.1.** This is the term that failed. Of the 48 us more, 15 are the waits for reloaded stacks: 23.3 instead of 8. I had taken 8.0 us for a reload, between 7.5 and 10.2; it took 11.0 to 11.3, nearer to [rows 8], and the half-width form didn't help. The Trainium skill's rule on ports (SBUF — State Buffer, Door 1: The DMA port swizzle), by which the waits would have come to 6 us, isn't borne out in the time: they came to nearly four times that. The rest, some 33 us, is the clock and the periods' own length, which no run parts exactly. Behind the stand a lower period came every 12.8 us at a clock of 0.50 (maxima negated at 543.65, 556.46 and 569.27), and the same periods in e4, where the order up to there is the same, every 10.1 at 0.84: 2.7 us of a period are the clock's. An upper one came every 20.6 us in e8, where the sum had 19.1. For all of the clock and of queues out of step I had put down 6 us.
- **Masks and maxima.** A lower and an upper period take 30.7 us together (10.1 at a clock of 0.84 and 20.6 at full clock), against 32.5 for a group in [rows 2]. I had 28.0, with VectorE as the bound. VectorE's own work was summed about right: it is busy 8.4 us of the lower period. TensorE's 26 us for the two was too low: it is busy 10.0 us of that lower period, 99% of it (part of that is the clock's), and 95.7 of 100 us in e4's upper ones, against VectorE's 90.3. So TensorE bounds the lower periods, and both are near their limit in the upper ones. The masked pass was priced well, even a little too high: 0.54 for 384 columns instead of 0.60, since its second instruction hides. Rival 2, my slower case, fell: right in sign, wrong in its cause. The plain reduction of 512 columns was 0.64 and not 0.59. The Trainium skill (VectorE: DVE Perf Modes, The TRN2 errata) gives 0.66 us for it; here the trace lies nearer to the rule than to the value that I kept from [rows 4].
- **Periods 14 and 15, 38 us; tail and feed-forward, 249.2.** 40.7 and 248.2 (816.1 to 1064.3). The longer row of weight loads cost next to nothing.
- **Rival 3 (slow reloads)** was the right event: 23.3 us of waiting, where it had 30 and the forecast 8. With the clock behind them e4 makes the whole worth 36 us (19 to 53).

An upper bound on the clock's share can be read from the windows. Before the change, from 361.4 to 772.8, the mean clock was 0.94: at most 25 us lost of 411. After it, from 364 to 816.1, it was 0.80: at most 90 us of 452, some 16 of them while TensorE stood anyway. The difference is about 50 us, beside a cost of 62. This is an estimate that takes TensorE's time to follow its clock in full, and in the lower periods it doesn't: by that rule 12.8 us at 0.50 would be 7.6 at 0.84, and they were 10.1. The fills of e13 raised the clock and gained nothing. So the clock's true share of the 62 must be smaller, and isn't measured. What the runs on the changed kernel show is that the burst ahead of the rows is worth some 20 us (e1), the reloads some 36 (e4), each with the clock behind it, and that a version built against both is still 15 us over the kernel before (e8). That short waits call the half clock up, and that it costs time, e6 and e11 show on the kernel before. The Trainium skill (TensorE: Matmul & The Clock Gate, HAM oscillation — how this bites in real kernels) reckons in the same way: the time at 1.2 GHz times a half, for waits on DMAs between bursts of matmuls. The trace agrees in kind, 0.50 for 4 to 5 us behind each of the four reload waits, and less in the amount, as the lower periods show. [Rows 2] had held the warning, 0.66 in 451.2 to 486, and I read it as a feature of that place rather than as something that a wait can call up anywhere.

## What to carry to other kernels

A change that makes TensorE wait more often must be charged with the clock: read from the kernel's own trace how long TensorE runs at 0.50 behind each wait that it already has, and add up to half of that for each new one, with a range: it was 4 to 5 us behind the reload waits here, and 55 us behind one wait of 2.6 us in e6. Count the DMAs that SP issues ahead of a small urgent one by their issue (0.46 us each here) and also by the bytes still under way, and put a planner's costs at what the trace shows for a whole load. A new order should be tried first with the transfers taken out, as in e4: it shows in one run whether the plan or its feeding is at fault.

## What was not expected of the hardware

- Five waits of TensorE of 1.6 to 2.8 us, 11.5 us in all, made the kernel before 58 us slower (45 to 70); one of 22 us made it 29 us slower (15 to 42).
- TensorE busy 100% with matmuls of 48 rows didn't keep its clock: it fell to 0.50 under three of the five fills at reloads and under the long one (e2). Busy with full rows it kept 1.00 (e9). In the lower periods the clock was higher with more full-row work, 0.54, 0.63, 0.76 in one execution each.
- Half clock isn't half speed: the same lower period took 12.8 us at 0.50 and 10.1 at 0.84, TensorE busy 99% or more of either.
- The two-input pass with a maximum costs as much as a plain reduction of the same columns (0.67 and 0.64 us for 512), and its instruction for the one-column result (0.14 us) is hidden by the next pass.
